# Expert rows of a routed feed-forward in four slot sizes (512, 256, 128, 64) in place of two

## The edit

Expert rows lie in sets of 512, 256, 128 and 64 rows, with 9, 9, 9 and 10 places; the size of an expert's sets is read from the bits of its count rounded up to 64. A set of 512 rows is run as two slots of 256 that share one load of weights; there are 37 sets and 46 slots. The order is one set of 64 rows first, then nine rounds of 512, 256, 128, 64. Transposes and splits run two slots ahead; layer 2's weights, the gathered rows and the results have three buffers each in place of two; the scatters lag the gathers by six slots in place of three. A 64-row slot packs its six hidden tiles three to a bank, and its layer 2 writes two halves of 128 columns into two halves of the partitions. The row of each expert's piece comes from one scan over the ends of all pieces (size by expert), and the expert of each set from a count of the ends that do not lie beyond its start, turned into a row by one small matmul.

```diff
-FULL, HALF = 32, 8
-STEPS = FULL + HALF
-NQ = 2 * FULL + HALF
+SIZE = (512, 256, 128, 64)
+CAP = (9, 9, 9, 10)
+BASE = tuple(sum(s * c for s, c in zip(SIZE[:l], CAP[:l])) for l in range(NL))
+CUTS = (-SIZE[0],) + SIZE[1:] + tuple(-s for s in SIZE[:-1])
+NSET = sum(CAP)
+NQ = sum(s * c for s, c in zip(SIZE, CAP)) // P
...
# r_dve: the layout (the 40 small steps after the copy of the counts give way to these)
+            step(V.tensor_tensor(li[:, :, :], nei[:, :].unsqueeze(1).to_broadcast([P, 2 * NL - 1, NE]),
+                                 cut7[:, :].unsqueeze(2).to_broadcast([P, 2 * NL - 1, NE]), ALU.bitwise_and))
...
+            step(V.tensor_tensor_scan(ends4[:, :, :].rearrange("p l e -> p (l e)"), lf7[:, 0:NL, :].rearrange("p l e -> p (l e)"),
+                                      lead[:, :, :].rearrange("p l e -> p (l e)"), 0.0, ALU.add, ALU.max))
...
+            step(V.tensor_tensor(past[:, :, :, :], pos[:, :, :].unsqueeze(1).to_broadcast([P, NL - 1, NE, NT]),
+                                 thr[:, :, :].unsqueeze(3).to_broadcast([P, NL - 1, NE, NT]), ALU.is_ge))
...
+            V.tensor_scalar(sdg[:, :], identb[:, 0:NSET], sid[:, 0:1], None, ALU.mult).then_inc(r_dg, 1)
...
+            step(V.tensor_tensor(past[:, :, :, :], past[:, :, :, :], jmp[:, :, :].unsqueeze(3).to_broadcast([P, NL - 1, NE, NT]), ALU.mult))
+            for l in range(NL - 1):
+                step(V.tensor_tensor(pos2[:, :, :], pos2[:, :, :], past[:, l, :, :], ALU.add))
...
# slots
+        SEQ = [(3, 0)] + [(l, i + (l == 3)) for i in range(CAP[0]) for l in range(4)]
+        def slots():
+            made, n0 = [], 0
+            for n, (l, i) in enumerate(SEQ):
+                col = (BASE[l] + SIZE[l] * i) // P
+                least = l == NL - 1
+                for half in range(max(SIZE[l] // SLOT, 1)):
+                    pn = min(SIZE[l], P)
+                    tiles = [(NQ + i // 2 if least and i % 2 else col + 2 * half + j, 0, pn) for j in range(max(min(SIZE[l], SLOT) // P, 1))]
+                    groups = ((0, 1, 2), (3, 4, 5)) if least else tuple((m,) for m in range(NM))
+                    made.append(Slot(n, FIRST[l] + i, len(tiles) * pn, tiles, groups, n0))
+                    n0 += len(groups)
+            return made
+        NS, LAG = len(SL), 6
+        turned = lambda s: [u for u in ([], [2, 3])[s] if u < NS] if s < 2 else [u for u in (s + 2,) if u < NS]
...
# weights, one load of each layer for a set
-            ge(sp, f_l1, (s - 2) * NM)
-            sp.dma_start(w13[w][:, :, :], w_d[:, :, bass.ds(e, W13)]).then_inc(f_w1[w], 16)
+            if n >= W3:
+                ge(sp, f_l1, done(last[n - W3]))
+            sp.dma_start(w13[n % W3][:, :, :], w_d[:, :, bass.ds(e, W13)]).then_inc(f_w1[n % W3], 16)
...
# layer 1 and layer 2 of a 64-row slot (small)
+                        o = (3 * q + i) * SM if small(s) else q * SLOT
+                        mm = products(bank[:, 2 + n % 4, o:o + N], pairs)
...
+                if small(s):
+                    for n, (l, v, c0) in enumerate(pairs):
+                        for u in range(2):
+                            mm = nc.tensor.matmul(bank[u * SM:(u + 1) * SM, 6 + w, 0:P], l, wt[:, v, c0 + u * P:c0 + (u + 1) * P],
+                                                  start=(n == 0), stop=(n == len(pairs) - 1))
...
# TensorE's order (ScalarE and VectorE alike)
             f_T_pe(pe, 0)
-            for s in range(STEPS):
+            f_T_pe(pe, 1)
+            for s in range(NS):
                 f_l1_pe(pe, s)
-                if s + 1 < STEPS:
-                    f_T_pe(pe, s + 1)
+                for u in turned(s):
+                    f_T_pe(pe, u)
                 if s:
                     f_l2_pe(pe, s - 1)
...
# GpSimd
-            for s in range(3, STEPS):
-                f_gather(pool, s)
-                f_scatter(pool, s - 3)
+            for s in range(NS + LAG):
+                if s < NS:
+                    f_gather(pool, s)
+                if s >= LAG:
+                    f_scatter(pool, s - LAG)
```

More of the change, by code:

```diff
@@ L16 @@
+from collections import namedtuple
 from contextlib import ExitStack
@@ L47 @@
 SLOT = 256
-FULL, HALF = 32, 8
-GRP = FULL // HALF + 1
-STEPS = FULL + HALF
-NQ = 2 * FULL + HALF
+SIZE = (512, 256, 128, 64)
+CAP = (9, 9, 9, 10)
+NL = len(SIZE)
+BASE = tuple(sum(s * c for s, c in zip(SIZE[:l], CAP[:l])) for l in range(NL))
+FIRST = tuple(sum(CAP[:l]) for l in range(NL))
+CUTS = (-SIZE[0],) + SIZE[1:] + tuple(-s for s in SIZE[:-1])
+NSET = sum(CAP)
+NQ = sum(s * c for s, c in zip(SIZE, CAP)) // P
 W3 = 3
@@ L209, in consts_pool, with sets_pool @@
                     nc.gpsimd.memset(asb[w][:, g, :], 1.0).then_inc(s_mz, 1)
+        NSETC = 5 * NL - 1
+        def sets_pool(pool):
+            for l in range(NL):
+                nc.gpsimd.iota(line4[:, l:l + 1], [[1, 1]], base=BASE[l] - SIZE[l] * FIRST[l], channel_multiplier=SIZE[l],
+                               allow_small_or_imprecise_dtypes=True).then_inc(s_set, 1)
+                nc.gpsimd.memset(base4[:, l:l + 1], float(BASE[l])).then_inc(s_set, 1)
+                nc.gpsimd.memset(turn[:, l, NE - 1:NE], 1.0 - NE).then_inc(s_set, 1)
+            for l, cut in enumerate(CUTS):
+                nc.gpsimd.memset(cut7[:, l:l + 1], cut).then_inc(s_set, 1)
         NCONST = 13
         def consts_dve(dve):
+            nc.vector.memset(turn[:, :, 0:NE - 1], 1.0).then_inc(s_set1, 1)
+            nc.vector.memset(lead[:, :, :], 0.0).then_inc(s_set1, 1)
             nc.vector.memset(eps_c[:, :], LN_EPS).then_inc(s_const, 1)
@@ L931, in r_dve @@
[L931 to L943, removed]
@@ L944, in r_dve @@
-            step(V.scalar_tensor_tensor(thr[:, :], prf[:, :], float(SLOT), Cx[:, :, 0], ALU.mult, ALU.add))
-            V.scalar_tensor_tensor(hx[:, :], h0[:, 0:1].to_broadcast([P, NE]), 2.0, OX[:, :], ALU.mult, ALU.add)
+            step(V.tensor_tensor_scan(Ci[:, :, :].rearrange("p e t -> p (e t)"), ones_row[:, 0:NE * NT], totp, 0.0, ALU.mult, ALU.add))
+            step(V.tensor_tensor(Cx[:, :, :].rearrange("p e t -> p (e t)"), Ci[:, :, :].rearrange("p e t -> p (e t)"), totp,
+                                 ALU.subtract))
@@ L946, in r_dve @@
+            first = Cx[:, :, 0]
+            V.scalar_tensor_tensor(nei[:, :], Ci[:, :, NT - 1], 63.0, first, ALU.add, ALU.subtract)
             step(V.tensor_tensor(pos[:, :, :].rearrange("p e t -> p (e t)"), bank[:, 0, 0:NE * NT],
                                  Cx[:, :, :].rearrange("p e t -> p (e t)"), ALU.add))
-            V.tensor_scalar(ob1[:, :], hx[:, :], float(P), float(FULL * SLOT), ALU.mult, ALU.add)
-            step(V.tensor_tensor(past[:, :, :], pos[:, :, :], thr[:, :].unsqueeze(2).to_broadcast([P, NE, NT]), ALU.is_ge))
@@ L950, in r_dve @@
[L950 to L955, removed]
@@ L956, in r_dve @@
-            step(V.tensor_tensor(past[:, :, :], past[:, :, :], jmp[:, :].unsqueeze(2).to_broadcast([P, NE, NT]), ALU.mult))
-            step(V.tensor_tensor(pos2[:, :, :], pos2[:, :, :], past[:, :, :], ALU.add))
+            dve.wait_ge(s_set, NSETC)
+            step(V.tensor_tensor(li[:, :, :], nei[:, :].unsqueeze(1).to_broadcast([P, 2 * NL - 1, NE]),
+                                 cut7[:, :].unsqueeze(2).to_broadcast([P, 2 * NL - 1, NE]), ALU.bitwise_and))
+            V.tensor_reduce(setp[:, :], line4[:, :], AX.X, ALU.min)
@@ new lines, in r_dve @@
+            step(V.tensor_copy(lf7[:, :, :], li[:, :, :]))
+            V.tensor_tensor(thr[:, :, :], lf7[:, NL:, :], first.unsqueeze(1).to_broadcast([P, NL - 1, NE]), ALU.add)
+            step(V.tensor_tensor(lead[:, :, 0], lf7[:, 0:NL, 0], base4[:, :], ALU.add))
+            step(V.tensor_tensor_scan(ends4[:, :, :].rearrange("p l e -> p (l e)"), lf7[:, 0:NL, :].rearrange("p l e -> p (l e)"),
+                                      lead[:, :, :].rearrange("p l e -> p (l e)"), 0.0, ALU.add, ALU.max))
@@ new lines, in r_dve @@
+            V.tensor_tensor(off[:, :], beg4[:, 0, :], first, ALU.subtract)
+            step(V.tensor_reduce(sid[:, :], held[:, :, :].rearrange("p l e -> p (l e)"), AX.X, ALU.add))
+            V.tensor_scalar(sdg[:, :], identb[:, 0:NSET], sid[:, 0:1], None, ALU.mult).then_inc(r_dg, 1)
+            V.tensor_tensor(pos2[:, :, :], pos[:, :, :], off[:, :].unsqueeze(2).to_broadcast([P, NE, NT]), ALU.add)
+            step(V.tensor_tensor(past[:, :, :, :], past[:, :, :, :], jmp[:, :, :].unsqueeze(3).to_broadcast([P, NL - 1, NE, NT]), ALU.mult))
@@ L986, in r_dve @@
                 r_onehot_dve(dve, i)
[L987 to L994, removed]
-            t = tab[:, 2 * FULL:NQ] if half else tab[:, 0:2 * FULL]
-            return t.rearrange("p (g c) -> p g c", g=HALF)
+                if i == 0:
+                    dve.wait_ge(r_id, 1)
+                    V.tensor_scalar(eoff[:, :], bank[0:1, 4, 0:NSET], float(WE), None, ALU.mult).then_inc(r_eoff, 1)
+            V.tensor_tensor(TE[:, :, :], bank[:, 4, 0:NSET].unsqueeze(2).to_broadcast([P, NSET, NE]),
```

(253 more changed lines are left out.)

111 lines of the change are left out of this document (39 added, 72 removed).

## The computation

```python
x = x + tanh(g_xattn) * mlstm_attention(layernorm(x), ctx)      # 8 sequences of 512 tokens, D = 256
xf = layernorm(x).reshape(4096, 256)
scores = sigmoid(xf @ gate.T + bias)                            # 9 experts
top, sel = top_k(scores, 2); top = top / sum(top)
cw = einsum('tk,tke->te', top, one_hot(sel, 9))
for e in range(9):                                              # hidden size 704
    h = silu(xf @ w1[e].T) * (xf @ w3[e].T)
    out += cw[:, e:e+1] * (h @ w2[e].T)
x = x + tanh(g_ffn) * out
```

## Where the time went without the edit

| | |
|---|---|
| median of three runs | 770.63 us |
| profiled execution: time, span | 770.07 us, 768.2 us |
| busy share of TensorE, VectorE, GpSimd, ScalarE | 85%, 67%, 53%, 50% |
| chain of work that ended last: matmuls of L1110 (both layers) | 50% |
| TensorE busy in each 52.00 us from 360 to 724 us | 51.20 to 51.21 us |
| DMA busy share, rate in the same stretches | 0.83 to 0.85, 259 to 262 GB/s |
| granted clock of TensorE in the same stretches | 1.00 |
| expert weights read: L1063 and L1068 | 40 x 1408 KB, 40 x 768 KB |

### Its profile

The page is one execution under the profiler, slowest core; times in us unless marked ns, Lnnn a source line. Parts: engine busy times, 40 slices in busy tenths (PEclk is TensorE's granted clock), DMA queues, the critical chain, the costliest instruction groups (busy, mean ns, idle before and its releaser), DMA issues.

```text
span 768.2 us, 18534 instructions
## 1 busy us (share of the span) xinstructions
PE 650.4 (85%) x6370; PEld 523.8 (68%) x6370; DVE 516.9 (67%) x1371; ACT 387.7 (50%) x987; POOL 410.1 (53%) x417
## 2 busy tenths in 40 slices
PE   3916799889989850479999999999999999999993
PEld 2412456556656640348989988989899899899892
DVE  8764899898989868934655555555655555655561
ACT  4743778878877740633444443444444334444340
POOL 5062899989999940032353543444544524444423
PEclk9965655575565555599999999999999999999997
DMA  9836798989999721634797896988977968879752
GB/s 299 270 112 165 208 308 276 286 265 288 277 289 316 246 102 14 268 104 148 217 319 231 243 320 208 284 246 253 297 258 214 320 203 277 274 236 302 240 131 45
DMA packets 85820, 179.74 MB, mean 234 GB/s; under 512 B 14881, under 2 KB 48546, under 8 KB 85730
## 3 DMA queue, kind: packets, MB, share of 16 engines
q1 hardware_dynamic: 63202, 140.10, 57.2%
q0 software_dynamic: 13824, 18.43, 11.0%
q10 hardware_dynamic: 8704, 20.06, 6.7%
HBM read 140.93 MB, written 38.67 MB: 234 GB/s over the span
## 4 chain that ended last, share of the span: by engine, by line
PE 56%; POOL 20%; DVE 9%; issue 7%; ACT 3%; DMA 2%; SPq 2%; POOLq 0%; DVEq 0%; ACTq 0%
PE bank L1110 50%; POOL whl L498 8%; POOL x L731 3%; POOL vp L579 2%; POOL qE L595 2%; POOL x L734 2%; PE bank L1104 2%; POOL kw L587 2%; DVE R L1005 1%; PE bank L312 1%; DMA EB<-e_d 1%; ACT qT L295 1%; DVE Qe L1002 1%; PE bank L748 1%; DVE wwin L239 1%
## 5 line engine op out<-in xcount | busy, mean ns | idle before, releaser
L1110 PE MATMUL bank<-xh,w 128*128 128x256 bf16 (+1 forms) x1760 | 268.2, 263 | 9.7 <-DVE xl L1166 6.5
L1092 POOL DMA_INDIRECT out<-res,TS x72 | 115.4, 1602 | 215.2 <-DVE res L1227 142.4
L1110 PE MATMUL bank<-xl,w 128*128 128x256 bf16 (+1 forms) x880 | 222.6, 263 | 0.0
L1183 ACT ACTIVATE sg<-bank 128x256 f32<-128x256 f32 (+1 forms) x240 | 86.8, 362 | 230.2 <-PE bank L1110 226.6
L1110 PEld LDWEIGHTS bank<-xh,w 128*128 128x128 bf16 x1760 | 165.7, 98 | 28.5 <-issue 11.9
L1213 DVE TENSOR_TENSOR hf<-sg,bank 128x256 f32<-128x256 f32 (+1 forms) x200 | 78.9, 394 | 120.9 <-ACT sg L1183 118.1
L1110 PE MATMUL bank<-w,hh 128*128 128x256 bf16 x864 | 140.0, 273 | 0.0
L1083 POOL DMA_INDIRECT xg<-y_d,TG x72 | 72.5, 1006 | 79.0 <-DVE TS L1040 48.4
L498 POOL TENSOR_TENSOR whl<-wst,whl 128x408 bf16<-128x408 f32 x96 | 95.2, 1018 | 35.9 <-ACT whl L483 35.9
L1110 PE MATMUL bank<-w,hlo 128*128 128x256 bf16 x360 | 98.1, 273 | 0.0
L1177 ACT CAST hh<-hf 128x256 bf16<-128x256 f32 (+1 forms) x240 | 90.4, 377 | 12.9 <-DVE hf L1215 11.8
(11 more groups left out here) (218 smaller groups left out, 1042.5 us busy)
## 6 DMA issues: line engine op xcount, KB each, us to landing
w<-w_d SPq DMA_DIRECT2D x40, 1408.0 KB
w<-w_d SPq DMA_DIRECT2D x40, 768.0 KB
wst<-in_wts SPq DMA_DIRECT2D x32, 612.0 KB, 6.0
w_d<-whl ACTq DMA_DIRECT2D x32, 612.0 KB, 6.9
vb<-in_kv SPq DMA_DIRECT2D x8, 528.0 KB, 5.1
xa<-in_x SPq DMA_DIRECT2D x8, 512.0 KB, 7.9
kT<-in_kv SPq DMA_DIRECT2D x8, 512.0 KB, 8.7
xc<-in_x SPq DMA_DIRECT2D x8, 512.0 KB, 8.1
```

The source lines that it names most:

```text
L1092: nc.gpsimd.indirect_dma_start(out, bass.IndirectOffsetOnAxis(ap=TS[:, c0:c0 + 1], axis=0), res[w][:, j, :], None, bounds_check=TOK - 1, o ...
L1110: mm = nc.tensor.matmul(dst, l, r, start=(n == 0), stop=(n == len(pairs) - 1))
L1183: nc.scalar.activation(sg[m % 2][0:K, 0:N], bank[0:K, 2 + (NM * w + m) % 4, 0:N], ACT.Silu).then_inc(f_sg, 1)
```

## Timing with the edit

Change in run time: -2.5%.

The changed kernel takes 751.44 us (median of four runs, 750.19 to 751.91) against 770.25 us: a ratio of 0.9754, 95% interval 0.9727 to 0.978, so 18.8 us less. The profiled executions show the same: spans of 768.2 and 748.4 us, 19.8 us apart.

A forecast was written before the change was run, and what follows sets the result against it. TensorE was taken to bound the kernel from the first expert step on. Work, layout, start and new waits summed to 770.6 - 9 - 2.3 - 3 + 1.5 = 758 us, range 746 to 769.

The forecast's parts named there:

- the bound: Expert phase: from the first expert step on, TensorE sets the time, busy 51.20 of every 52.00 us.
- Work by rows: Expert steps on TensorE: 410 us before, 401 us for the slots after, 9 us less.
- the 5.8 of the forecast: Expert phase: a whole 128-row step takes 0.22 + 3.69 + 17 x 0.109 = 5.8 us.
- The mis-sized term: Expert phase: a 64-row slot takes 4.2 us, so the ten take 42 us.
- two bounds: Cost of a 64-row slot: 2.9 us if time follows rows, 5.8 us as for twice the rows.
- back to back: Expert phase: TensorE's chain runs through the matmuls of one line without pause, 109 ns a matmul at 256 rows.
- The start: Start of expert phase: a 64-row slot in front and operands split two ahead return 3 us.
- New waits at the short slots: Short slots: three buffers should cover them; 1.5 us allowed for new waits on weights.
- Layout: VectorE's chain from the copy of the counts to the first one-hot: 13.7 to about 11.4 us, 2.3 less.
- Fewer loads of weights: Expert weights: loads of a pair fall from 40 to 37; no gain in time entered in the sum.
- The tail stays: End of the kernel: no change in time entered in the sum.

## Afterwards

### Why the prediction was right, and where its sum was not

The forecast was 758 us, 12.6 us less than before; measured were 751.44, 18.8 less. The direction and the bound were right: TensorE sets the time from the first expert layer to the last, and **the main cause of the gain is that this stretch shrank from 420.3 to 395.2 us: about 16 us less work, for 8704 rows in place of 9216, and about 9 us less of waits and of slow clock behind them**. The kernel before, given only transposes and splits two steps ahead (its scatters lagging by four steps in place of three), took 409.6 us for the stretch: 10.7 of the 25.1 us come with that part alone, and the other 14.4 with the sizes and the rest. The parts:

- *Work by rows.* The forecast took 410 us for the steps before and 401 for the slots after, 9 less. In the kernel before with splits two steps ahead, where TensorE has no gap, five steps, four of 256 rows and one of 128, last 51.18 us, so a 128-row step is 51.18 - 4 x 11.36 = 5.74 us, near the 5.8 of the forecast, and the work before 32 x 11.36 + 8 x 5.74 = 409.4 us. After, a round of 512, 256, 128 and 64 rows lasts 43.33 us, so a 64-row slot is 43.33 - 3 x 11.36 - 5.74 = 3.5 us and the work 27 x 11.36 + 9 x 5.74 + 10 x 3.5 = 393.5 us. That is 16 less. The mis-sized term is the 64-row slot: taken at 4.2 us, between two bounds, it measured 3.5. Its 66 layer-1 matmuls take 29 ns each, near half of the 56 ns at 128 rows, although each still loads a full 128 x 128 weight; its 34 half-wide layer-2 matmuls take 1.07 us, where 17 wide ones take 1.86.
- *The half-wide matmuls overlap.* With them put back to 17 matmuls of 256 columns, and VectorE's scaling of their result to one instruction, the kernel took 758.41 us, 7 more, with TensorE still busy 52.00 of 52.00 us. By the trace a pair takes 63 ns (1.07 us for 17), hardly more than the 56 ns of one 128-column matmul, and 64 weight columns alone do not shorten a matmul (109 ns at 256 columns, as with 128). The Trainium skill, "TensorEngine Tiling (Array Packing)", section "Key Properties", says that different tiles of the array can load weights and multiply in parallel; the trace agrees.
- *Gaps in the steady part.* The forecast summed the steps to 410 us and did not set that beside the 420 us that the phase lasted; the 51.20 busy of 52.00 us were read as "back to back". The 0.8 us was a wait: behind a 128-row layer 2 the split of the next step's rows was not done. Five steps last 52.13 us with it and 51.18 without, so it costs 0.95 us, and seven of them 6.6 us. That the transposes and splits two ahead close them is shown from both sides: put into the kernel before, they took it from 771.13 to 761.52 us (9.6 less, gaps and start together); taken alone out of the changed kernel, they cost 23.4 us (774.84), with 23.3 us of waits for that split in the trace. So they are worth more in the changed kernel, whose short slots hide less, and the four sizes without them were 0.5% slower than the kernel before.
- *The start.* Forecast 3 us less by a short slot in front and operands split two ahead. From the start of the first layer 1 to the end of the second one of 256 rows (335.23 to 354.72 before; 338.24 to 358.94 after, with the 64-row slot in front), the time beyond the price of the matmuls there fell from 4.6 to 2.4 us: 2.2 less. Before, 2.65 us of it were a wait for a split, and some 1.7 us a clock that the forecast did not see: behind that wait the granted clock was 0.50 (1.2 GHz in place of 2.4) from 347 to 350 us, and the second layer 1 took 9.03 us, where 66 such matmuls take 7.37 at 1.00. After, the wait did not go; it moved behind the second slot, since the splits of slots 2 and 3 come only after it, and is 1.15 us; the clock stayed at 1.00 behind it.
- *New waits at the short slots.* Forecast 1.5 us, measured none: TensorE is busy 52.00 of 52.00 us.
- *Layout.* Forecast 2.3 us less, measured 2.4 (13.69 to 11.33).
- *Fewer loads of weights.* They were given no gain, rightly: with all 40 loads and the old buffers TensorE was as gapless, 52.00 of 52.00, at a DMA share of 0.86.
- *Not in the forecast: 4 us lost at the start of the kernel.* VectorE's cast of a constant, 1.13 us before, took 9.69 us, until GpSimd's row of memsets was over at 11.28, and the layout began 4.3 us late. With GpSimd made to begin its memsets after those constants the cast took 0.23 us, the layout began 3.5 us earlier and the kernel took 746.79 us; where the other 0.8 us come from was not tried. The Trainium skill, "SBUF — State Buffer", section "Who interferes with whom", says that GpSimd and VectorE's two-port modes share a pair of ports and the one that issues first blocks the other fully; the trace agrees that VectorE waits whole, and here it does so through a row of 20 memsets, not one. In which mode the cast ran no row shows.
- *Not in the forecast: a longer tail and a later first slot.* "The tail stays" was wrong by 2.2 us (12.7 to 14.9): the last three slots are 256, 128 and 64 rows, TensorE runs through them faster than their scatters, each of which waits for the one before to land (3.8 us each). And from the layout's end to the first layer 1 it takes 1.1 us more, since the transposes of slot 1, whose gather comes later, stand ahead of it on TensorE: with transposes and splits one slot ahead, where they do not, it takes 24.4 us from the first one-hot to the first layer 1, as in the kernel before, against 25.5. The tail was not tried by itself.

So the gain on TensorE was forecast at less than half its size, and 4.3 + 2.2 + 1.1 us of losses elsewhere, none forecast, took over a quarter of the whole back: -16 - 6.6 - 2.2 - 2.4 + 7.6 = -19.6, against 19.8 us between the spans. That the total came out inside the range forecast, 746 to 769 us, is in part luck: without these losses it would by this sum have been about 744 us.

### What to carry to other kernels

Set the sum of the steps beside the time that the phase takes: a few microseconds of difference are waits, and a wait that the profile calls "issue" can still be for a neighbour's result, so look at what the next instruction reads. Before work is cut into shorter pieces, ask what each piece hides: the shorter the layer in between, the farther ahead its inputs must be made, and here splits one slot ahead in place of two made the difference between 774.84 and 751.44 us. After a change of constants at the head of a kernel look at the first ten microseconds as well, where a row of GpSimd instructions can hold up all that VectorE has to make first.

### What the hardware showed that was not expected

- A bf16 matmul of 64 columns, with its own load of 128 x 128 weights, takes 29 ns in the steady part, 56 ns at 128 columns and 109 at 256, at a granted clock of 1.00: time follows columns down to 64, and the weight load, whose row says 98 ns, does not show.
- Two 128-column matmuls with 64-column weights into different halves of the partitions take 63 ns together.
- A 128 x 128 cast on VectorE that takes 0.23 us alone took 9.69 us behind a chain of GpSimd memsets; in the kernel before, started 0.2 us earlier, it took 1.13. What decides between the two was not tried; in the kernel with layer 2 of 64 rows unpaired it started at 1.58 us and still took 9.80.
